# Second attention: the output projection as three one-pass products of split parts

**Trace summary.** One profiled execution on the slowest core, in us unless ns is written; L12 is line 12 of the kernel. 1 busy time (PEld: TensorE's weight loads), 2 busy tenths in 40 slices (PEclk: granted clock), 3 DMA queues, 4 the chain that ended last, 5 costly groups with the idle time before them and its releaser, 6 DMA issues. The chain is left out here.

```text
span 516.1 us, 9418 instructions; the slowest of 8 cores (504.6 to 516.1 us)
## 1 busy us (share of the span) xinstructions
PE 399.6 (77%) x3281; PEld 254.7 (49%) x3281; DVE 353.7 (69%) x1153; ACT 299.7 (58%) x575; POOL 183.1 (35%) x313
## 2 busy tenths in 40 slices
PE   0593896889989989999666576599999999983234
PEld 0372463544445455453344233487777777652013
DVE  3468695897998898885332777766666666653494
ACT  1346862888787887887111657436565555653264
POOL 7000068543844835221330044323443344201020
PEclk9995796899999999999876769799999999999556
DMA  8880156568800000000003000000000000000100
GB/s 178 223 265 15 40 101 126 60 69 239 149 2 2 2 1 2 1 2 1 1 29 86 1 0 0 1 1 1 2 2 1 2 1 1 2 1 18 34 1 30
DMA packets 65969, 21.84 MB, mean 42 GB/s; under 512 B 53939, under 2 KB 63562, under 8 KB 65922
## 3 DMA queue, kind: packets, MB, share of 16 engines
q1 hardware_dynamic: 64650, 19.77, 17.3%
q10 hardware_dynamic: 1272, 1.48, 1.3%
HBM read 17.76 MB, written 3.48 MB: 41 GB/s over the span
## 5 line engine op out<-in xcount | busy, mean ns | idle before, releaser
L1008 ACT ACTIVATE heads_e<-heads_psB 128x512 f32<-128x512 f32 (+3 forms) x160 | 85.8, 559 | 24.5 <-PE heads_psB L1179 22.9
L1984 ACT ACTIVATE attn_e<-attn_masked_scores,attn_negm 128x709 f32<-128x709 f32 (+5 forms) x96 | 58.5, 610 | 50.1 <-DVE attn_negm L2031 50.1
L2031 DVE CUSTOM_DVE_ANT_0 attn_masked_scores<-attn_psS,attn_mask 128x709 f32<-128x709 f32 (+5 forms) x96 | 49.3, 559 | 23.8 <-PE attn_psS L2118 13.9
L1179 PE MATMUL heads_psB<-heads_qT,heads_kT 98*128 98x197 bf16 (+2 forms) x320 | 56.5, 266 | 8.0 <-ACT heads_e L1008 7.9
L1060 DVE CUSTOM_DVE_ANT_0 heads_masked<-heads_psA,raw_mask 128x454 bf16<-128x454 f32 (+3 forms) x128 | 50.7, 422 | 13.4 <-PE heads_psA L1168 13.3
L1168 PE MATMUL heads_psA<-heads_kT,heads_qT 96*128 96x454 bf16 (+6 forms) x256 | 56.4, 304 | 1.5 <-ACT heads_qT L984 1.0
L1196 PE MATMUL heads_psO<-heads_e,heads_v 128*32 128x197 f32 (+5 forms) x640 | 51.7, 382 | 1.4 <-POOL heads_e L964 1.4
L1055 DVE TENSOR_REDUCE heads_mpart<-heads_psA 128x1 f32<-128x512 f32 x64 | 41.4, 651 | 3.2 <-PE heads_psA L1168 3.1
L964 POOL TENSOR_SCALAR_AFFINE_SELECT heads_e<-heads_e 128x512 f32<-128x512 f32 (+1 forms) x48 | 27.3, 607 | 40.0 <-ACT heads_e L1008 40.0
L1179 PEld LDWEIGHTS heads_psB<-heads_qT,heads_kT 98*128 98x128 bf16 x320 | 26.4, 98 | 26.9 <-ACT heads_qT L988 10.5
L1168 PEld LDWEIGHTS heads_psA<-heads_kT,heads_qT 96*128 96x128 bf16 (+1 forms) x256 | 19.9, 103 | 29.5 <-DVE heads_mpart L1055 14.1
(11 more groups left out here) (373 smaller groups left out, 965.7 us busy)
## 6 DMA issues: line engine op xcount, KB each, us to landing
front_w<-in_L_ffn_w SPq DMA_DIRECT2D x2, 1024.0 KB, 13.7
q_scratch<-qkv_o SPq DMA_DIRECT2D x6, 256.0 KB, 2.6
raw_raw<-q_scratch SPq DMA_DIRECT2D x32, 48.0 KB, 3.3
front_w<-in_L_ffn_w_gate SPq DMA_DIRECT2D x1, 1024.0 KB, 17.8
front_w<-in_L_ffn_w_up SPq DMA_DIRECT2D x1, 1024.0 KB, 20.3
front_w<-in_L_ffn_w_down SPq DMA_DIRECT2D x1, 1024.0 KB, 15.4
all_wc<-in_L_attn_Wc SPq DMA_DIRECT2D x1, 1024.0 KB, 11.0
all_wq<-in_L_attn_Wq SPq DMA_DIRECT2D x2, 512.0 KB, 13.3
```

The costliest lines, as they stand in the source:

```text
L1008: act.activation(e[:, s, r, B_AT[u]:B_AT[u] + B_COLS[u]], psB[:, (r + u) % 2, 0:B_COLS[u]], ACT.Exp, scale=HD ** -0.5).then_inc(s_exp, 1)
L1179: last = pe.matmul(psB[:, (r + u) % 2, at:at + cols], kT[:, s, j * P:(j + 1) * P], qT[:, r, q0:q0 + cols], start=True, stop=True)
L1984: act.activation(e[0:rows, s, hh, E_AT[j]:E_AT[j] + w], masked[0:rows, u % 4, 0:w], ACT.Exp, bias=negm[0:rows, s, u:u + 1], scale=-1.0, ac ...
L2031: dve.tensor_tensor_reduce(masked[0:rows, u % 4, 0:w], psS[0:rows, b0:b0 + w], mask[0:rows, K_AT[j]:K_AT[j] + w], -1.0, 3e38, ALU.add, ALU ...
```

**Starting point.**

- time, median of 3 runs: 513.31 us (511.88 to 514.21)
- profiled execution, its own time: 517.83 us
- its span on the slowest core (core 1): 516.1 us
- spans of the 8 cores: 504.6 to 516.1 us
- TensorE busy (matmuls), whole span: 399.6 us, 77%
- VectorE: 353.7 us, 69%
- ScalarE: 299.7 us, 58%
- GpSimd: 183.1 us, 35%
- the second attention's pairs lie at: about 340 to 473 us
- granted TensorE clock there: 1.00

**Reference program.**

```python
def _L1_attn_ref(source, Wq, bq, Wk, bk, Wv, bv, Wc, bc):
    q = jnp.einsum('bld,hdk->bhlk', source, Wq) + bq[None, :, None, :]
    k = jnp.einsum('bld,hdk->bhlk', source, Wk) + bk[None, :, None, :]
    v = jnp.einsum('bld,hdk->bhlk', source, Wv) + bv[None, :, None, :]
    scores = jnp.einsum('bhqd,bhkd->bhqk', q, k) / math.sqrt(dk)
    mask = jnp.triu(jnp.full((Ln, Ln), -jnp.inf, dtype=scores.dtype), k=1)
    attn = jax.nn.softmax(scores + mask, axis=2)
    out = jnp.einsum('bhqk,bhkd->bhqd', attn, v)
    heads = out.transpose(0, 2, 1, 3).reshape(out.shape[0], Ln, -1)
    return heads @ Wc + bc
...
h = h + _L1_attn_ref(_layernorm(h, axis=-1), L1_attn_Wq, ...)
```

**Change tried.** The projection `hT x wc` of each pair is made as three products of fp32r parts (upper x upper, upper x rest of the weights, rest x upper), summed in PSUM. ScalarE's copy of psO (psL for the last pair) now writes the rounded upper part; VectorE subtracts it from PSUM to give the rest, at the step V5 (for the last pair behind L5), ahead of the steps that follow in its order. GpSimd casts and subtracts to give the two parts of the pair's 128x256 weights. TensorE's first product with v of the next pair waits for VectorE's rest instead of ScalarE's copy, since both read psO.

```diff
@@ -1870,7 +1870,7 @@
         vl = xn[:, 0:NT // 2, :].rearrange("p a n -> p (a n)").rearrange("p (hh t d) -> p hh t d", hh=2, d=DK)
         negm, sums, rs = sb("negm", [P, 2, 12]), sb("sums", [P, 2, 12]), sb("rs", [P, 2, 12])
         e = sb("e", [P, 2, 2, E_COLS])
-        hT = sb("hT", [P, 2, OWN_TILES * P])
+        h_parts, wc_parts = [sb(f"hT_{n}", [P, 2, OWN_TILES * P]) for n in PARTS], [sb(f"wc_{n}", [P, 2, D]) for n in PARTS]
         psS = k.ps(ctx, "psS", [P, 4 * BANK], F32)
         psO = k.ps(ctx, "psO", [P, BANK], F32)
         psP = k.ps(ctx, "psP", [P, 2 * BANK], F32)
@@ -1882,6 +1882,7 @@
                                                                   "q_upper_ready", "q_rest_ready", "k_upper_ready", "k_rest_ready")]
         s_xn, s_tr, s_xT, s_pick, s_own = sem("normed"), sem("turned"), sem("xT_ready"), sem("own_picked"), sem("own_copied")
         s_q, s_k, s_v, s_qo, s_ko, s_vo = sem("q_made"), sem("k_made"), sem("v_made"), sem("q_out"), sem("k_out"), sem("v_out")
+        s_hr, s_cu, s_cr = sem("hT_rest_ready"), sem("wc_upper_ready"), sem("wc_rest_ready")
         s_S, s_max, s_exp, s_rcp, s_vp = sem("scores"), sem("maxima"), sem("exps"), sem("recips"), sem("vp_ready")
         s_pv, s_hT, s_W, s_h = sem("pv"), sem("hT_ready"), sem("out_projected"), sem("h_added")
 
@@ -1909,12 +1910,13 @@
 
             @block.gpsimd
             def _(pool):
-                pool.memset(hT[:, :, OWN_T:OWN_TILES * P], 0.0).then_inc(s_init, 1)
+                for part in h_parts:
+                    pool.memset(part[:, :, OWN_T:OWN_TILES * P], 0.0).then_inc(s_init, 1)
                 pool.memset(sums[:, :, :], 1.0).then_inc(s_init, 1)
                 pool.memset(rs[:, :, :], 0.0).then_inc(s_init, 1)
 
                 pool.memset(mask[:, :], 0.0).then_inc(s_init, 1)
-                pool.wait_ge(s_init, 4)
+                pool.wait_ge(s_init, 5)
                 for j in range(NT):
                     for a0, c0, n in MASKS[j]:
                         n = min(n, WIDTH[j] - a0)
@@ -1933,6 +1935,15 @@
                     pool.wait_ge(s_ku, m + 1)
                     rest_part(pool, k_parts[1][:, s, :], kk[:, s, 0:SPLIT_KEYS], k_parts[0][:, s, :]).then_inc(s_kr, 1)
 
+                def out_weights(p):
+
+                    s = p % 2
+                    if p >= 2:
+                        pool.wait_ge(s_W, p - 1)
+                    upper_part(pool, wc_parts[0][:, s, :], wc[:, p, :]).then_inc(s_cu, 1)
+                    pool.wait_ge(s_cu, p + 1)
+                    rest_part(pool, wc_parts[1][:, s, :], wc[:, p, :], wc_parts[0][:, s, :]).then_inc(s_cr, 1)
+
                 rests(0)
 
                 pool.wait_ge(s_own, 1)
@@ -1945,6 +1956,8 @@
                         pool.wait_ge(s_k, m + 1)
                         k.weight_parts(pool, m + 2, s_wu, 2 * m, s_wr)
 
+                    if m >= 1:
+                        out_weights(m - 1)
                     pool.wait_ge(s_vo, m + 1)
                     pool.wait_ge(s_rcp, m + 1)
                     if m >= 1:
@@ -1956,11 +1969,13 @@
                     ins.then_inc(s_vp, 1)
 
                 s = (PAIRS - 1) % 2
+                out_weights(PAIRS - 2)
                 pool.wait_ge(s_vo, PAIRS)
                 for j in range(NT):
                     pool.wait_ge(s_rcl, j + 1)
                     pool.tensor_tensor(vl[:, :, j, :], v[:, s, j, :].rearrange("p (hh d) -> p hh d", hh=2),
                                        rs[:, s, 2 * j:2 * j + 2].unsqueeze(2).to_broadcast([P, 2, DK]), ALU.mult).then_inc(s_vl, 1)
+                out_weights(PAIRS - 1)
 
             @block.scalar
             def _(act):
@@ -1994,11 +2009,11 @@
                         act.wait_ge(s_pv, it)
                         if it >= 3:
                             act.wait_ge(s_W, it - 2)
-                        act.activation(hT[:, 1 - s, 0:OWN_T], psO[:, 0:OWN_T], ACT.Copy).then_inc(s_hT, 1)
+                        act.activation(one_pass(h_parts[0][:, 1 - s, 0:OWN_T]), psO[:, 0:OWN_T], ACT.Copy).then_inc(s_hT, 1)
                     elif what == "L5":
                         act.wait_ge(s_pvl, 1)
                         act.wait_ge(s_W, it - 1)
-                        act.activation(hT[:, s, 0:OWN_T], psL[:, 0:OWN_T], ACT.Copy).then_inc(s_hT, 1)
+                        act.activation(one_pass(h_parts[0][:, s, 0:OWN_T]), psL[:, 0:OWN_T], ACT.Copy).then_inc(s_hT, 1)
 
             @block.vector
             def _(dve):
@@ -2069,6 +2084,12 @@
                         if j == 0:
                             dve.wait_ge(s_vp, it - 1)
                         dve.reciprocal(rs[:, s, 2 * j:2 * j + 2], sums[:, s, 2 * j:2 * j + 2]).then_inc(s_rcl, 1)
+                        if j == NT - 1:
+                            dve.wait_ge(s_hT, it + 1)
+                            rest_part(dve, h_parts[1][:, s, 0:OWN_T], psL[:, 0:OWN_T], h_parts[0][:, s, 0:OWN_T]).then_inc(s_hr, 1)
+                    elif what == "V5":
+                        dve.wait_ge(s_hT, it)
+                        rest_part(dve, h_parts[1][:, o, 0:OWN_T], psO[:, 0:OWN_T], h_parts[0][:, o, 0:OWN_T]).then_inc(s_hr, 1)
                     elif what[0] == "W":
                         p = of_out(it, what)
                         dve.wait_ge(s_W, p + 1)
@@ -2160,7 +2181,7 @@
                     if j == 0:
                         pe.wait_ge(s_vp, it)
                         if it >= 2:
-                            pe.wait_ge(s_hT, it - 1)
+                            pe.wait_ge(s_hr, it - 1)
                     rows = K_ROWS[j]
                     for hh in range(2):
                         last = pe.matmul(psO[DK * hh:DK * hh + DK, OWN * j:OWN_T], vp[0:rows, hh, j, :], e[0:rows, s, hh, E_AT[j]:E_AT[j] + Q_OWN[j]],
@@ -2180,7 +2201,8 @@
 
                 def out(it, p):
 
-                    pe.wait_ge(s_hT, p + 1)
+                    pe.wait_ge(s_hr, p + 1)
+                    pe.wait_ge(s_cr, p + 1)
                     if it < PAIRS - 2:
                         pe.wait_ge(s_vo, it + 2)
                     elif it == PAIRS - 2:
@@ -2189,7 +2211,9 @@
                         pe.wait_ge(s_vo, PAIRS)
                         pe.wait_ge(s_h, p + 1)
                     for c in range(OWN_TILES):
-                        last = pe.matmul(psP[:, c * D:(c + 1) * D], hT[:, p % 2, c * P:(c + 1) * P], wc[:, p, :], start=True, stop=True)
+                        for i, (wi, xi) in enumerate(TERMS):
+                            last = pe.matmul(psP[:, c * D:(c + 1) * D], one_pass(h_parts[xi][:, p % 2, c * P:(c + 1) * P]), one_pass(wc_parts[wi][:, p % 2, :]),
+                                             start=(i == 0), stop=(i == len(TERMS) - 1))
                     last.then_inc(s_W, 1)
 
                 for it, what in steps():
...
```

More of the change, by code:

```diff
@@ L1970, in _ @@
                                    psS[:, t % 4 * BANK:t % 4 * BANK + D].rearrange("p (c n) -> p c n", c=DC), ACT.Copy).then_inc(s_xT, 1)
-                act.wait_ge(s_init, 4)
+                act.wait_ge(s_init, 5)
                 for it, what in steps():
@@ L2016, in _ @@
                 dve.tensor_copy(k.hown[:, :, :], psS[:, 0:OWN_TILES * D].rearrange("p (c n) -> p c n", n=D)).then_inc(s_own, 1)
-                dve.wait_ge(s_init, 4)
+                dve.wait_ge(s_init, 5)
                 dve.wait_ge(s_mask, sum(len(parts) for parts in MASKS))
@@ L2093, in _ @@
                 last.then_inc(s_pick, 1)
-                pe.wait_ge(s_init, 4)
+                pe.wait_ge(s_init, 5)
                 pe.wait_ge(s_xr, TILES)
```

**After the run.** Change in run time: +1.7%.

The changed kernel takes 521.01 us (median of 4 runs, 518.24 to 523.42) against 513.47 us for the kernel before (median of 4 runs). The ratio is 1.0168, with a 95% interval from 1.0119 to 1.0218: about 7.5 us slower.

The account below looks back on a forecast made before the run. TensorE was taken to set the pace, together with the end of VectorE's projection addition. Middle steps +2.0 us, last pair's late reciprocal +1.9 and last projections with final rest -0.2 made +3.7 us: 517.0 us, range 514.0 to 519.6.

Parts of the forecast that it names:

- The waits that it named: Second attention: VectorE subtracts 355 PSUM columns (0.5 us) after ScalarE's copy, before reciprocals and projection addition, which begins near 405.7, not 405.24.
- The step that failed: the last pair: Last pair of the second attention: +1.9 us for a late second reciprocal, -0.2 us for last projections and final rest.
- the late reciprocals: Last pair: second reciprocal comes at 463.9 instead of 460.73 us, second last product starts at 464.6 instead of 462.67: +1.9 us.
- two faster projections: End of the second attention: the last two projections, in one-pass products, give back 0.37 us each.
- the last subtraction: End of the last pair: VectorE's subtraction for the final rest costs 0.55 us.
- The middle pairs: Five steps of the second attention: q product starts about 0.4 us later instead of 0.37 earlier, +2.0 us in all.
- The saving on TensorE: Each projection: nine one-pass products take 1.1 to 1.2 us against 1.56, 0.37 us less per step, 2.9 us over eight.
- GpSimd's splitting of the weights: Second attention: GpSimd splits the weights a pair ahead, so it costs nothing.

**Why the prediction was wrong.**

The forecast was slower, 517.0 us with a range up to 519.6. The kernel did become slower, but took 521.0 us. The waits that it named, for VectorE's subtraction ahead of its reciprocals and of its addition of the projection, are there; its sum took every duration at the full TensorE clock, and that is the step that failed.

**Main cause.** In the last pair of heads VectorE used to take the reciprocals for the first two products with v (L0 and L1) together. The change puts the subtraction for the pair before between them, and it waits for ScalarE's copy. TensorE, which had gone straight on, is idle for 1.7 us ahead of L1 and the pair ends later. In the trace of the changed kernel the granted TensorE clock falls from 1.00 to 0.50 on all eight cores 12 to 18 us ahead of the end of the stretch (from the first q product to the last addition to `hown`), where it had fallen at most 4 us ahead of it: on six cores 1 to 2 us behind the wait ahead of L1, on two as that wait began. Put into the kernel before with nothing else changed, this one subtraction of 0.53 us made the kernel take 1.0099 times as long (1.0066 to 1.0132), about 5 us more. With the changed kernel's subtraction moved behind the second reciprocals, the clock held until 2 to 6 us ahead of the end and the time came down from 521.0 to 516.4 us. Over all the traces, the clock fell early (over 10 us ahead of the end) on 21 of the 24 cores with this wait, and on 2 of the 24 without it.

**The step that failed: the last pair.** The forecast gave it +1.9 us for the late reciprocals, -0.74 us for two faster projections and +0.55 us for the last subtraction, +1.7 us in all. The first term was right: in the kernel before with the subtraction alone, a core that kept its clock took 20.09 us from the last v addition (VectorE's addition of the bias to v) to the last `hown` addition, 1.9 us more than the 18.21 us before. The other two terms cancel: with the order put right in the changed kernel, that time was 18.21 us as well. What was missing is that all durations were taken at the full clock. The stretch behind the last v addition grew by 5.7 us on core 1 (from 18.22 to 23.93 us) and 4.8 us on core 3. Less the 1.9 us of order, 2.9 to 3.8 us are the clock's, in agreement with the 3.9 us between the cores with and without it where only the subtraction was added. Behind the fall the nine products of a projection start about 0.21 us apart instead of 0.12, so that they took 2.29 us (472.83 to 475.12 us) where they had been counted at 1.1 to 1.2, more than the 1.56 us of the fp32 ones at the full clock. The "faster projections give back 0.37 us each" became a loss.

The Trainium skill, "TensorE: Matmul & The Clock Gate", section "Back-to-back issue gap", gives the gap of a single matmul of N columns, its weight load not counted, as N/1.2 ns at the low clock and N/2.4 + 2.5 ns at the high one, which makes 213 and 109 ns for 256 columns; the trace agrees at the low level (0.21 us) and lies a little above it at the high one (0.12 us). The same page's section "HAM oscillation — how this bites in real kernels" describes a TensorE that waits for a DMA between bursts of work and runs the next burst at the half rate; the trace shows the half rate behind waits as well, of 1.8 us ahead of L0 and 1.7 us ahead of L1, but here they were for GpSimd's product, the second one late through VectorE's order.

**The middle pairs: the right wait, and a sum that is close partly by luck.** Forecast: +0.4 us for each of five pairs, +2.0 us. Measured: +2.3 us on core 1, as four distances between q products (+0.80, then +0.26 or so three times) and +0.72 us ahead of the last v product. The subtraction (0.53 us, estimated at 0.5) put VectorE's addition 0.38 us later, as forecast; the q product came 0.26 us later only, because it had not followed the addition as closely before. So the addition cost 0.26 us and not 0.4 ahead of each of the four q products. Two other places made up for it: once TensorE waited 0.47 us for GpSimd's product, since the reciprocals came late behind the subtraction in the step before the first projection (0.54 us of the 0.80), and the last v product waited 0.90 us for the addition and came 0.72 us later instead of 0.4. With the subtractions moved behind the additions too, q products lay 15.38 us apart instead of 15.86 and the stretch took 132.8 us on four cores, where the kernel before took 133.3.

**The rest.** The saving on TensorE was taken too large: by the records a projection takes 1.34 us in place of 1.56 us, 0.22 us less and not 0.37, because the second product starts 0.22 us behind the first, only the others 0.12 us apart, and the last record lasts 0.28 us. With fp32 projections in the changed kernel the q products lay as far apart as with one-pass ones, so the saving was lost behind VectorE (with the subtraction behind the addition it shows: 15.38 us against 15.61 us before), and the stretch was 1.4 us longer only through the last two projections at the low clock. The clock fell just as early there, so it isn't the smaller load of TensorE that brings it down. GpSimd's splitting of the weights, forecast as free, appears in none of TensorE's listed waits. The sum of what was measured: 2.3 us in the middle pairs and 4.8 us behind the last v addition, of which 1.9 us are order and 2.9 us clock (3.8 us on two cores), agree with the 7.0 us by which the stretch grew on core 3.

**What stays open.** The same wait of 1.67 us took the clock on five cores and left it on three, and with both orders mended two of eight cores still lost it, at the wait ahead of L0. On two of the eight cores of the changed kernel the clock fell as the wait ahead of L1 began, so there that wait can't have set it off. So the clock is near its edge in the last pair in either kernel, and the wait ahead of L1 makes an early fall far more frequent; what decides on a single core was not tried. Each count is of one profiled execution per kernel.

**What to carry to other kernels.**

A short instruction on an engine that isn't the bottleneck can cost many times its length by its place in the order: put work whose result is needed a stage later behind what other engines wait for now, in VectorE's idle time. A forecast that puts a new wait in front of TensorE in a thinly filled stretch should also be worked out at the lower clock, with everything behind it. And where cores start a stage at different moments, compare the stage's own length on each core, not the spans.

**What the runs showed of the hardware.**

- Two idle times of TensorE of 1.8 and 1.7 us, 1.4 us apart in the last pair, went with a fall of the granted clock to 0.50, on six cores behind the second and on two as it began; the clock stayed there for the rest of the stretch in the changed kernel. In the kernel before, a wait of 1.66 us (ahead of L0) without the second went by without it on all eight cores (the clock fell 2.5 us ahead of the stretch's end at the earliest), and with both orders put right one of 1.8 us did on six of eight.
- The same code with the same wait kept the clock on three cores (135.1 us) and lost it on five (138.9 us) of one execution; on four of the five it came back to 1.00 for a while within the last 8 us.
- In the projection, at the full clock, an fp32 product of 256 columns shows as two records and a one-pass product as one. Behind the first of a projection (0.32 and 0.22 us) the fp32 records start 0.216 us apart and the one-pass records 0.118 us: three one-pass products took 0.35 us against 0.43 us for an fp32 one, about four fifths. The Trainium skill, "FP8 and Floating Point Precision", section "TensorE Precision Notes", counts four passes for true fp32, of the upper and lower halves of both operands; the spacing is in keeping with it (0.43 us against 0.12 us, 3.7 times).
- VectorE's subtraction of 355 columns from PSUM took 0.53 us, GpSimd's cast and subtraction of a 128x256 block of weights 0.40 and 0.73 us.
